# A gated attention block with routed experts on one core: loads in order of use, ScalarE's copies ahead of the weights, and a third expert block in flight

## The chip, the cores and the metric

One core of a Trainium2 chip runs the whole program. The metric is the device time of one execution, in microseconds. TensorE (PE) multiplies and transposes, VectorE (DVE), ScalarE (ACT) and GpSimd (POOL) work elementwise, SyncE (SP) only issues DMAs here; ScalarE and POOL issue some too. TensorE writes into eight PSUM banks, which the code calls bank[0] to bank[7].

## The reference

```
x = x + tanh(g_xattn) * xattn(ctx, ctx, layernorm(x))     # x, ctx: (8, 128, 256)
x = x + tanh(g_ffn) * ffn(layernorm(x))

xattn(k, v, q): 16 heads of 8 channels, L = 256
  kv[i, j, l] = k[i, l] * v[j, l]
  out[j, l] = sum_i (causal_conv(kv, ssm_kernel) + kv * D)[i, j, l] * q[i, l]
ffn(x): 1024 rows of 256, 8 experts of 256 -> 512 -> 256
  route = sigmoid(x @ router_w); each row goes to its best expert only
  out = (silu(x @ gate_w[e]) * (x @ up_w[e])) @ down_w[e] * max_prob
```

All inputs and the output are float32.

## The kernel before

The kernel is written by hand: each engine has one straight program, and semaphores order them. The order of the calls in an engine's program is the order in which it works.

**Loads.** x and ctx come as eight blocks of 128 rows by 256 (two heads of all eight batches each), ctx from SP's queue, x half from ScalarE's and half from SP's. The convolution filter goes padded to DRAM (L458) and comes back as Toeplitz matrices, toep, two to four heads a load (L293, L463). SP then loads the weights of eight experts, 24 pieces of 512 KB in four groups (L303).

**Heads.** Work on x and ctx is in four groups of four heads. TensorE transposes keys (turn_k) and normalised queries (turn_q); ScalarE copies them out (copy_k, copy_q), normalises x (normalise_x, needing VectorE's shift) and takes square roots (root). For each head h, POOL multiplies (products, L360) into a ring of four heads, TensorE convolves (convolve, three matmuls, L954 to L956), VectorE multiplies with the query (multiply, L660 to L666) and sums (reduce, L676). Behind each group TensorE transposes the sums (turn_att, L970), VectorE adds them to x (add_x, L686), TensorE transposes the result x2 (turn_x2, L984), ScalarE copies it (copy_x2T, L512) and TensorE forms the router's logits (L993).

**Weight pieces.** Each float32 piece becomes two float16 halves, high and low. ScalarE makes high (L505), and POOL or VectorE makes low as the difference (split_low, L367, L812); for POOL's pieces ScalarE also scales the whole piece first (scale, L489). Piece q's halves are written where piece q-4 lay, or a Toeplitz group for the first four, so high(q) waits for the low half of q-4, or for a convolution. POOL_SPLITS lists POOL's seven pieces in order; POOL does three of them among its products.

**Routing.** From z (L734) to store (L799) VectorE works out each row's place in blocks of 128 rows with one expert each, up to 15 blocks. TensorE has a few small matmuls there and filler: keep_busy(n) issues n matmuls of 512 float32 columns (L888), warm(n) n of 128 (L927); both multiply data that nobody uses. A float32 matmul stands as two records in the trace.

**Experts.** POOL gathers block s's rows (L387) and sends its results (L396), each an indirect DMA; from block 5 on a gather is queued behind the send of five blocks earlier. For block s: VectorE normalises (L806), TensorE transposes (turn_x, L1059), ScalarE and VectorE make high and low of it (copy_xT L540, low_xT L817), TensorE multiplies with gate and up (gate_up, L1074), ScalarE applies silu (L545), VectorE multiplies (gated, L830), TensorE transposes (turn_h, L1095), copy_hT (L551) and low_hT (L823) make halves, TensorE multiplies with down, and VectorE combines (L839). The function one(s) of each engine is one step; finish is the last. Steps 1 to 6 also split two weight pieces each. In this input 11 blocks have rows.

## Time and profile before

| | us |
|---|---|
| median of 3 runs | 156.59 |
| the three runs | 158.34, 156.59, 152.87 |
| the profiled execution | 153.0 |
| its span | 151.0 |
| TensorE busy | 122.5 (81%) |
| VectorE busy | 107.5 (71%) |
| POOL busy | 75.7 (50%) |
| ScalarE busy | 68.2 (45%) |
| mean granted TensorE clock | 0.93 |

The span runs from the first to the last instruction of the profiled execution. Busy shares are means over the whole span. The stages lie at about 0 to 67 us (heads), 67 to 83 (routing) and 83 to 151 (experts). A granted clock of 1.00 is 2.4 GHz and 0.50 is 1.2 GHz.

### The profile page before, as it was taken

Reading aid. Unit: us, or ns where it says so; the run is one execution under the profiler, and the core shown is the slowest. Engines: PE = TensorE matmul, PEld = TensorE weight load, DVE = VectorE, ACT = ScalarE, POOL = GpSimd, SP = SyncE. Lnnn points to the kernel's source line nnn. Section 1 sums busy time; section 2 is a strip of 40 time slices with the busy share of each in tenths; the row PEclk is TensorE's granted clock in tenths of the full one; section 3 lists DMA queues with packets and bytes.
Section 4 is the critical chain, followed back from the end, with each engine's and each line's share of the span. In section 5 each row is a group of like instructions: output and inputs, shape, how many; then the busy total and the mean of one; then the engine's idle time right before and its main releaser. Section 6 shows DMA issues by size and latency. Waiting matters only on the chain.

```text
span 151.0 us, 2210 instructions
## 1 busy us (share of the span) xinstructions
PE 122.5 (81%) x590; PEld 76.6 (51%) x591; DVE 107.5 (71%) x228; ACT 68.2 (45%) x115; POOL 75.7 (50%) x80
## 2 busy tenths in 40 slices
PE   5908997996999679669669867999999989993830
PEld 5806553444555355564334334766677656661520
DVE  0456279999899996980578878999999955551320
ACT  0516433087988900610690255678666633221300
POOL 6299288675549999960000742065444652202040
PEclk9985799999999999955956999999999999999998
DMA  3999999999997000000042231012112103010010
GB/s 92 283 240 288 390 408 410 409 412 405 408 409 297 15 0 0 0 4 0 0 176 105 53 88 35 2 37 70 39 40 64 52 24 73 1 39 29 4 39 4
DMA packets 9629, 20.57 MB, mean 136 GB/s; under 512 B 1677, under 2 KB 5808, under 8 KB 9488
## 3 DMA queue, kind: packets, MB, share of 16 engines
q1 hardware_dynamic: 7184, 17.05, 29.9%
q0 software_dynamic: 1056, 2.51, 6.0%
q10 hardware_dynamic: 1376, 0.84, 2.1%
q8 instruction: 7, 0.11, 0.3%
q14 instruction: 6, 0.05, 0.1%
HBM read 18.26 MB, written 2.53 MB: 138 GB/s over the span
## 4 chain that ended last, share of the span: by engine, by line
PE 26%; issue 22%; DVE 20%; POOL 16%; ACT 5%; DMA 5%; ACTq 3%; POOLq 0%; DVEq 0%
POOL out_dram L396 6%; PE banks L888 6%; PE banks L1074 5%; POOL ring L360 4%; DVE att L676 4%; POOL xcs L387 3%; PE banks L954 3%; DVE store_w L812 3%; POOL store_w L367 3%; PE banks L955 3%; DMA kpad_dram<-kpad 3%; PE banks L956 3%; ACT xcs L452 2%; DMA xcs<-rows_dram,fetch 2%; DVE ring L660 2%
## 5 line engine op out<-in xcount | busy, mean ns | idle before, releaser
L1074 PE MATMUL banks<-store_w,ring 128*128 x264 | 46.5, 326 | 5.3 <-issue 2.5
L360 POOL TENSOR_TENSOR ring<-kT 128x440 f32<-128x440 f32 x32 | 33.9, 1095 | 12.0 <-PE banks L956 9.0
L1074 PEld LDWEIGHTS banks<-store_w,ring 128*128 128x128 f16 x264 | 25.1, 98 | 21.0 <-issue 6.8
L505 ACT ACTIVATE store_w<-store_w 128x1024 f16<-128x1024 f32 x24 | 24.7, 1049 | 15.3 <-POOL store_w L367 9.2
L396 POOL DMA_INDIRECT out_dram<-ring,store x11 | 11.1, 1005 | 35.1 <-DVE ring L839 35.1
L387 POOL DMA_INDIRECT xcs<-rows_dram,fetch x11 | 13.6, 1233 | 21.1 <-DVE miss L787 16.4
L812 DVE SCALAR_TENSOR_TENSOR store_w<-store_w 128x1024 f16<-128x1024 f32 x17 | 20.6, 1219 | 0.0
L676 DVE TENSOR_REDUCE att<-ring 128x128 f32<-128x1024 f32 x16 | 19.3, 1209 | 0.0
L954 PE MATMUL banks<-ring,store_w 128*128 128x416 f32 x32 | 15.1, 556 | 3.6 <-POOL ring L360 1.4
L367 POOL TENSOR_TENSOR store_w<-store_w 128x1024 f16<-128x1024 f32 x7 | 15.0, 2175 | 2.8 <-ACT store_w L505 2.8
L660 DVE TENSOR_TENSOR ring<-banks,qT 128x512 f32<-128x512 f32 x16 | 11.0, 685 | 5.7 <-PE banks L956 5.7
L955 PE MATMUL banks<-ring,store_w 128*128 128x416 f32 x32 | 14.5, 536 | 0.0
L956 PE MATMUL banks<-ring,store_w 128*128 128x416 f32 x32 | 14.1, 521 | 0.0
L888 PE MATMUL banks<-qT,ident 128*128 128x512 f32 x20 | 13.7, 832 | 0.0
L830 DVE SCALAR_TENSOR_TENSOR ring<-banks,ring 128x512 f32<-128x512 f32 x11 | 7.6, 688 | 8.5 <-PE banks L1074 8.5
L551 ACT ACTIVATE ring<-banks 128x512 f16<-128x512 f32 x10 | 6.0, 597 | 14.2 <-PE banks L1095 14.2
L901 PE MATMUL banks<-ident,xcs 128*128 128x128 f32 x32 | 5.9, 316 | 4.7 <-ACT xcs L452 4.3
L545 ACT ACTIVATE ring<-banks 128x512 f32<-128x512 f32 x11 | 6.5, 593 | 7.2 <-PE banks L1074 7.1
L956 PEld LDWEIGHTS banks<-ring,store_w 128*128 128x128 f32 x32 | 6.4, 199 | 5.5 <-issue 5.5
L955 PEld LDWEIGHTS banks<-ring,store_w 128*128 128x128 f32 x32 | 6.4, 199 | 5.5 <-issue 5.5
L666 DVE TENSOR_TENSOR ring<-banks,qT 128x384 f32<-128x384 f32 x16 | 8.8, 550 | 0.0
L823 DVE SCALAR_TENSOR_TENSOR ring<-banks,ring 128x512 f16<-128x512 f32 x10 | 6.9, 692 | 2.3 <-ACT ring L551 2.2
(116 smaller groups left out, 152.3 us busy)
## 6 DMA issues: line engine op xcount, KB each, us to landing
store_w<-in_L_ffn_gate_w_dram SPq DMA_DIRECT2D x8, 512.0 KB, 12.4
store_w<-in_L_ffn_up_w_dram SPq DMA_DIRECT2D x8, 512.0 KB, 13.1
store_w<-in_L_ffn_down_w_dram SPq DMA_DIRECT2D x8, 512.0 KB, 14.0
store_w<-kpad_dram SPq DMA_DIRECT2D x3, 512.0 KB, 8.6
rows_dram<-xcs SPq DMA_DIRECT2D x1, 1036.0 KB, 3.9
xcs<-in_ctx_dram SPq DMA_DIRECT2D x8, 128.0 KB, 4.0
xcs<-in_x_dram ACTq DMA_DIRECT2D x4, 128.0 KB, 3.9
xcs<-in_x_dram SPq DMA_DIRECT2D x4, 128.0 KB, 3.6
```

Of the source, the lines that this page charges most:

```text
L360: nc.gpsimd.tensor_tensor(kv[:, u, a].rearrange("p (r n) -> p r n", r=APART), strided(k, 0, [(0, APART), (1, FIRSTS * B)]), strided(k, 0, ...
L367: nc.gpsimd.tensor_tensor(part(q, 1), whole(q), part(q, 0), ALU.subtract).then_inc(pool_low, 1)
L387: pool.indirect_dma_start(out=xb[:, s, :], out_offset=None, in_=rows_dram, in_offset=bass.IndirectOffsetOnAxis(ap=fetch[:, s:s + 1], axis= ...
L396: pool.indirect_dma_start(out=out, out_offset=bass.IndirectOffsetOnAxis(ap=store[:, s:s + 1], axis=0), in_=yo[:, s % 2, :], in_offset=None ...
L505: nc.scalar.activation(part(q, 0), whole(q), ACT.Copy, scale=1.0 if q in POOL_SPLITS else WSCALE).then_inc(high_made, 1)
L676: nc.vector.tensor_reduce(o, prod[:, u].rearrange("p i a n o -> p a n i o"), AX.XY, ALU.add).then_inc(att_made, 1)
L812: nc.vector.scalar_tensor_tensor(out=part(q, 1), in0=whole(q), scalar=WSCALE, in1=part(q, 0), op0=ALU.mult, op1=ALU.subtract).then_inc(dve ...
L888: nc.tensor.matmul(bank[into][:, :], ident[:, :], data.rearrange("p a l -> p (a l)"), start=True, stop=True)
L954: nc.tensor.matmul(bank[2 * par][:, LEFT * B:NP], toep[:, h, P:L], cols[0], start=True, stop=True)
L955: nc.tensor.matmul(bank[2 * par + 1][:, LEFT * B:NP], toep[:, h, 0:P], cols[0], start=True, stop=False)
L956: nc.tensor.matmul(bank[2 * par + 1][:, LEFT * B:NP], toep[:, h, P:L], cols[1], start=False, stop=True).then_inc(conv_done[u], 1)
L1074: mm = nc.tensor.matmul(out, x_parts[:, x_low, k * P:k * P + P], w.rearrange("p o n -> p (o n)"), start=first, stop=(k == chunks - 1 and x ...
```

## The change

- SP issues all loads of x and ctx, two blocks of each in turn. ScalarE issues both Toeplitz loads of the first four heads, and the loads of the two gates later.
- ScalarE: tanh ahead of the normalisation of groups 2 and 3; copies of those groups' queries ahead of all scale and high; scale and high in another order. The rstd and shift of groups 2 and 3 on VectorE one head earlier.
- POOL's seven pieces are 0, 4, 1, 5, 8, 2, 6 instead of 0, 1, 4, 2, 5, 6, 3; the first split goes ahead of head 11.
- TensorE: key transpositions one convolution later, warm(6) before the first queries, warm(8) in place of keep_busy(2), keep_busy(5) for 4, warm(6) before block 0's products; turn_x(1) and turn_x(2) between gate and up.
- VectorE copies the last piece of x2T, and makes a third count, n_more[2], for a semaphore value.
- Experts: in step s an engine does turn_h, copy_hT, low_hT, down and combine for block s-2 instead of s-1; finish ends three blocks instead of two, the last but one down going to bank[0] or bank[1].

```diff
@@ -47,7 +47,7 @@
-    POOL_SPLITS = (0, 1, 4, 2, 5, 6, 3)
+    POOL_SPLITS = (0, 4, 1, 5, 8, 2, 6)
...
@@ -278,26 +287,20 @@
         @block.sync
         def _(sp):
-            for i in range(BLOCKS):
-                sp.dma_start(cs[:, i, :], two_heads(ctx, i)).then_inc(ctx_in[i // 2], 16)
-            for i in range(BLOCKS // 2, BLOCKS):
...
-            def toep_from(h0, h1, arrived):
-                sp.dma_start(toep[:, h0:h1, :],
-                             bass.AP(kpad_dram.tensor, h0 * (P + L), [[1, P], [P + L, h1 - h0], [1, L]])
-                             ).then_inc(arrived, 16)
-
+            for t in range(GROUPS):
+                for i in (2 * t, 2 * t + 1):
+                    sp.dma_start(cs[:, i, :], two_heads(ctx, i)).then_inc(ctx_in[t], 16)
+                for i in (2 * t, 2 * t + 1):
+                    sp.dma_start(xrow[:, i, 0:L], two_heads(x, i)).then_inc(x_in[t], 16)
             sp.wait_ge(kpad_out, 16)
-            toep_from(TR // 2, TR, toep_in[0])
             for t in range(1, GROUPS):
-                toep_from(t * TR, t * TR + TR, toep_in[t])
...
@@ -366,19 +369,20 @@
-            for h in range(12):
+            for h in range(11):
                 products(h)
             split_low(0)
+            products(11)
             products(12)
+            split_low(4)
+            products(13)
             split_low(1)
-            products(13)
-            split_low(4)
             products(14)
             products(15)
+            split_low(5)
+            split_low(8)
             split_low(2)
-            split_low(5)
             split_low(6)
-            split_low(3)
...
@@ -424,8 +428,6 @@
         def _(act):
             act.dma_start(conv_k[:, :], conv_kernel).then_inc(conv_in, 16)
             act.dma_start(skip[:, :], conv_skip.rearrange("(h o) -> h o", o=1)).then_inc(conv_in, 16)
-            for i in range(BLOCKS // 2):
-                act.dma_start(xrow[:, i, 0:L], two_heads(x, i)).then_inc(x_in[i // 2], 16)
             act.wait_ge(consts_step, 1)
...
@@ -460,29 +462,23 @@
             act.wait_ge(kpad_out, 16)
-            act.dma_start(toep[:, 0:TR // 2, :],
-                          bass.AP(kpad_dram.tensor, 0, [[1, P], [P + L, TR // 2], [1, L]])).then_inc(toep_first, 16)
-            act.dma_start(gates[:, 0:1], g_xattn.partition_broadcast(P)).then_inc(gates_in, 16)
-            act.dma_start(gates[:, 1:2], g_ffn.partition_broadcast(P)).then_inc(gates_in, 16)
+            act.dma_start(toep[:, 0:TR // 2, :], toeplitz(0, TR // 2)).then_inc(toep_first, 16)
+            act.dma_start(toep[:, TR // 2:TR, :], toeplitz(TR // 2, TR // 2)).then_inc(toep_in[0], 16)
             root(0)
             normalise_x(0)
             act.wait_ge(q_turned, 1)
             keep_heads(copy, Q_BANK[0][0], qT, 0, TR // 2, qT_first)
             copy_k(1)
             root(1)
+            act.dma_start(gates[:, 0:1], g_xattn.partition_broadcast(P)).then_inc(gates_in, 16)
+            act.dma_start(gates[:, 1:2], g_ffn.partition_broadcast(P)).then_inc(gates_in, 16)
             normalise_x(1)
             copy_k(2)
             copy_k(3)
             copy_q(1)
             root(2)
-            normalise_x(2)
-            copy_q(2)
-            normalise_x(3)
-            copy_q(3)
             act.wait_ge(gates_in, 32)
             nc.scalar.activation(tanhs[:, :], gates[:, :], ACT.Tanh).then_inc(tanh_made, 1)
-
-            nc.scalar.activation(spare[:, :], std[:, 0, 0:1], ACT.Sqrt)
...
@@ -512,27 +508,35 @@
-            for q in POOL_SPLITS[:4]:
-                scale(q)
+            normalise_x(2)
+            normalise_x(3)
+            copy_q(2)
+            copy_q(3)
+            scale(0)
             high(0)
+            scale(4)
+            high(4)
+
+            nc.scalar.activation(spare[:, :], std[:, 0, 0:1], ACT.Sqrt)
+            scale(1)
+            scale(5)
+            copy_x2T(0)
             high(1)
-            high(4)
-            copy_x2T(0)
-            for q in POOL_SPLITS[4:]:
-                scale(q)
+            scale(8)
+            scale(2)
+            scale(6)
+            high(5)
+            high(8)
+            copy_x2T(1)
             high(2)
-            copy_x2T(1)
-            high(5)
             high(6)
-            high(3)
             copy_x2T(2)
             copy_x2T(3)
             root(3)
-            copy_x2T(4)
             act.wait_ge(z_made, 1)
             nc.scalar.activation(enz[:, :, :], z[:, :, :], ACT.Exp, scale=-1.0).then_inc(enz_made, 1)
-            for q in range(7, EARLY + 2):
+            for q in DVE_SPLITS[:3]:
                 high(q)
             def copy_xT(s, par):
@@ -552,7 +556,8 @@
-                copy_hT(s - 1, 1 - par)
+                if s > 1:
+                    copy_hT(s - 2, par)
                 if split:
                     high(s * 2 + EARLY)
                 silu(s, par)
...
@@ -560,9 +565,10 @@
                     high(s * 2 + EARLY + 1)
                 copy_xT(s + 1, 1 - par)
-            def finish(s, par):
+            def finish(s, par, turns):
+                copy_hT(s - 2, par)
+                silu(s, par)
                 copy_hT(s - 1, 1 - par)
-                silu(s, par)
                 for i in range(2):
                     act.wait_ge(last_turned, i + 1)
@@ -571,6 +577,8 @@
                                          scale=HSCALE).then_inc(last_high, 1)
             copy_xT(0, 0)
+            for q in DVE_SPLITS[3:5]:
+                high(q)
             silu(0, 0)
             copy_xT(1, 1)
             act.wait_ge(experts_made, 1)
...
@@ -627,12 +635,12 @@
-            dve.wait_ge(k_turned, 2)
-            keep_heads(nc.vector.tensor_copy, K_BANK[0][1], kT, TR // 2, TR // 2, kT_second)
             dve.wait_ge(x_in[0], 32)
             link(row_stats(0, 0, 2))
             link(row_means(0, 0, 2))
             spread(0, 0, 2)
+            dve.wait_ge(k_turned, 2)
+            keep_heads(nc.vector.tensor_copy, K_BANK[0][1], kT, TR // 2, TR // 2, kT_second)
             inverse(0, 0, 2, 1)
...
@@ -705,7 +713,7 @@
                     spread(0, 4, BLOCKS)
-                if h == 2:
+                if h == 1:
...
@@ -720,6 +728,9 @@
             spread(1, 0, BLOCKS)
+            dve.wait_ge(x2_turned, 5)
+            nc.vector.tensor_copy(x2T[:, 7, :, :].rearrange("p k c -> p (k c)"),
+                                  bank[X2_BANK[4]][:, KD * P:2 * KD * P]).then_inc(x2T_last, 1)
...
-                nc.vector.tensor_reduce(n_more[:, :], cmpp[:, :, :], AX.X, ALU.add)
+                nc.vector.tensor_reduce(n_more[:, 0:2], cmpp[:, :, :], AX.X, ALU.add)
+                nc.vector.tensor_reduce(n_more[:, 2:3], cmpp[:, 1, 1:TURNS - 1], AX.X, ALU.add)
...
@@ -831,30 +843,33 @@
             def one(s, par, split=False):
-                low_hT(s - 1, 1 - par)
                 normalise(s + 1, 1 - par, (s + par) * 8 + 16)
+                if s > 1:
+                    low_hT(s - 2, par)
                 if split:
                     split_low(s * 2 + EARLY)
+                low_xT(s + 1, 1 - par)
                 gated(s, par)
-                low_xT(s + 1, 1 - par)
                 if split:
                     split_low(s * 2 + EARLY + 1)
-                combine(s - 1, 1 - par, None if isinstance(s, int) and s < 3 else (s - 1 - (1 - par)) * 8)
-
-            def finish(s, par):
+                if s > 1:
+                    combine(s - 2, par, None if s < 4 else (s - 2 - par) * 8, y_bank(par))
+
+            def finish(s, par, turns):
+                low_hT(s - 2, par)
+                gated(s, par)
                 low_hT(s - 1, 1 - par)
-                gated(s, par)
-                combine(s - 1, 1 - par, (s - 1 - (1 - par)) * 8)
+                combine(s - 2, par, turns * 16, y_bank(par))
                 for i in range(2):
                     dve.wait_ge(last_high, i + 1)
                     nc.vector.scalar_tensor_tensor(out=hT[:, par, 1, i * F // 2:(i + 1) * F // 2],
@@ -862,20 +877,21 @@
                                                    scalar=HSCALE,
                                                    in1=hT[:, par, 0, i * F // 2:(i + 1) * F // 2],
                                                    op0=ALU.mult, op1=ALU.subtract).then_inc(last_low, 1)
-                combine(s, par, (s - par) * 8)
-
+                combine(s - 1, 1 - par, (s - 1 - (1 - par)) * 8, bank[1 - par][:, 0:L])
+                combine(s, par, (s - par) * 8, y_bank(par))
+
+            split_low(3)
             split_low(7)
-            split_low(8)
             normalise(0, 0, 16)
             low_xT(0, 0)
             normalise(1, 1, 16)
             split_low(9)
             split_low(10)
+            low_xT(1, 1)
             gated(0, 0)
-            low_xT(1, 1)
             split_low(11)
             dve.wait_ge(experts_made, 1)
-            steps(dve, one, finish)
+            steps(dve, one, finish, with_turns=True)
         @block.tensor
...
@@ -938,6 +954,7 @@
             turn_k(1)
+            warm(6)
             turn_q(0)
...
@@ -995,12 +1015,12 @@
             convolve(0)
+            convolve(1)
             turn_k(2)
-            convolve(1)
+            convolve(2)
             turn_k(3)
-            convolve(2)
+            convolve(3)
...
@@ -1024,9 +1044,9 @@
             turn_x2(2)
+            warm(8)
             turn_x2(3)
             logits(2)
-            keep_busy(2, some_q)
             turn_att(4)
             logits(3)
             turn_x2(4)
...
@@ -1051,7 +1071,7 @@
             mm.then_inc(slots_done, 1)
-            keep_busy(4, some_q)
+            keep_busy(5, some_q)
...
                 pe.wait_ge(xT_low, s + 1)
                 product(bank[par][:, :], xT[:, par], e * 3, KD, F).then_inc(gate_done, 1)
+                between()
                 product(bank[2 + par][:, :], xT[:, par], e * 3 + 1, KD, F).then_inc(up_done, 1)
             def turn_h(s, par):
...
@@ -1098,42 +1119,51 @@
+                    turn_x(s + 1, 1 - par)
+                else:
+                    gate_up(s, par, lambda: turn_x(s + 1, 1 - par))
+                if s > 1:
+                    down(s - 2, par, None)
+
+            def finish(s, par, turns):
+                turn_h(s - 2, par)
+                gate_up(s, par)
                 turn_h(s - 1, 1 - par)
-                gate_up(s, par)
-                turn_x(s + 1, 1 - par)
-                down(s - 1, 1 - par)
-
-            def finish(s, par):
-                turn_h(s - 1, 1 - par)
-                gate_up(s, par)
-                down(s - 1, 1 - par)
+                down(s - 2, par, None)
                 turn_last_h(s, par)
-                down(s, par, last=True)
+                down(s - 1, 1 - par, bank[1 - par][:, 0:L])
+                down(s, par, None, last=True)
             pe.wait_ge(experts_made, 1)
             turn_x(0, 0)
-            gate_up(0, 0)
-            turn_x(1, 1)
+            warm(6)
+            gate_up(0, 0, lambda: turn_x(1, 1))
             steps(pe, one, finish)
```

**VectorE where the expert stage begins.** In these rows L812 (L824 after the change) is a low half, L806 (L818) normalises, L817 (L829) and L830 (L842) are low_xT and gated. Before:

```order
L812 SCALAR_TENSOR_TENSOR store_w<-store_w 128x1024 x2
L806 TENSOR_SCALAR ring<-xcs 128x256
L817 SCALAR_TENSOR_TENSOR ring<-banks,ring 128x256
L806 TENSOR_SCALAR ring<-xcs 128x256
L812 SCALAR_TENSOR_TENSOR store_w<-store_w 128x1024 x2
L830 SCALAR_TENSOR_TENSOR ring<-banks,ring 128x512
L817 SCALAR_TENSOR_TENSOR ring<-banks,ring 128x256
L812 SCALAR_TENSOR_TENSOR store_w<-store_w 128x1024
```

and after the change:

```order
L824 SCALAR_TENSOR_TENSOR store_w<-store_w 128x1024 x2
L818 TENSOR_SCALAR ring<-xcs 128x256
L829 SCALAR_TENSOR_TENSOR ring<-banks,ring 128x256
L818 TENSOR_SCALAR ring<-xcs 128x256
L824 SCALAR_TENSOR_TENSOR store_w<-store_w 128x1024 x2
L829 SCALAR_TENSOR_TENSOR ring<-banks,ring 128x256
L842 SCALAR_TENSOR_TENSOR ring<-banks,ring 128x512
L824 SCALAR_TENSOR_TENSOR store_w<-store_w 128x1024
```

The first two low halves were pieces 7 and 8 and are now 3 and 7; low_xT(1) now stands ahead of gated(0).

**TensorE where the heads end.** L993 (L1013) are logits, L970 (L987) transposes attention sums, L984 (L1001) transposes x2, L888 (L904) is keep_busy and L943 is warm. Before:

```order
L993 MATMUL banks<-wrc,kT 128x8 x4
L970 MATMUL banks<-ident,att 128x128 x2
L984 MATMUL banks<-ident,xcs 128x128 x6
L993 MATMUL banks<-wrc,kT 128x8 x4
L888 MATMUL banks<-qT,ident 128x512 x2
L970 MATMUL banks<-ident,att 128x128 x2
L993 MATMUL banks<-wrc,kT 128x8 x2
L984 MATMUL banks<-ident,xcs 128x128 x2
L993 MATMUL banks<-wrc,kT 128x8 x2
L888 MATMUL banks<-qT,ident 128x512
```

and after the change:

```order
L1013 MATMUL banks<-wrc,kT 128x8 x4
L987 MATMUL banks<-ident,att 128x128 x2
L1001 MATMUL banks<-ident,xcs 128x128 x4
L943 MATMUL banks<-ident 128x128 x8
L1001 MATMUL banks<-ident,xcs 128x128 x2
L1013 MATMUL banks<-wrc,kT 128x8 x4
L987 MATMUL banks<-ident,att 128x128 x2
L1013 MATMUL banks<-wrc,kT 128x8 x2
L1001 MATMUL banks<-ident,xcs 128x128 x2
L1013 MATMUL banks<-wrc,kT 128x8 x2
L904 MATMUL banks<-qT,ident 128x512
```

The two matmuls of 512 columns between logits and the last attention transposition are gone, and eight of 128 columns stand between the two transpositions of x2.

**VectorE in step 2 of the experts.** L823 (L835) is low_hT, L839 (L851) combine. Before:

```order
L823 SCALAR_TENSOR_TENSOR ring<-banks,ring 128x512
L806 TENSOR_SCALAR ring<-xcs 128x256
L812 SCALAR_TENSOR_TENSOR store_w<-store_w 128x1024
L830 SCALAR_TENSOR_TENSOR ring<-banks,ring 128x512
L817 SCALAR_TENSOR_TENSOR ring<-banks,ring 128x256
L812 SCALAR_TENSOR_TENSOR store_w<-store_w 128x1024
L839 SCALAR_TENSOR_TENSOR ring<-banks,xcs 128x256
```

and after the change:

```order
L818 TENSOR_SCALAR ring<-xcs 128x256
L835 SCALAR_TENSOR_TENSOR ring<-banks,ring 128x512
L824 SCALAR_TENSOR_TENSOR store_w<-store_w 128x1024
L829 SCALAR_TENSOR_TENSOR ring<-banks,ring 128x256
L842 SCALAR_TENSOR_TENSOR ring<-banks,ring 128x512
L824 SCALAR_TENSOR_TENSOR store_w<-store_w 128x1024
L851 SCALAR_TENSOR_TENSOR ring<-banks,xcs 128x256
```

Normalise now comes first, low_hT and combine are those of block 0 instead of block 1, and low_xT stands ahead of gated.

## Rows read from the trace of the kernel before

**Rows 1.** The page, section 2: granted clock in 40 slices of 3.8 us, tenths of full.

```profile
PEclk9985799999999999955956999999999999999998
```

**Rows 2.** Timeline: start us, us, engine, line, operation [idle before <- what ended it].

```profile
0.82 5.16 SPq L288 DMA_DIRECT2D xcs<-in_ctx_dram  x8
...
3.91 0.14 DVE L587 TENSOR_TENSOR kpad<-conv_k,skip 16x1 f32<-16x1 f32 x1
...
4.54 0.47 ACTq L458 DMA_DIRECT2D kpad_dram<-kpad  x1
...
10.05 0.20 ACT L435 ACTIVATE std<-std 128x2 f32<-128x2 f32 x1 [3.58 <-issue]
```

**Rows 3.** Timeline of TensorE: convolutions 0 and 1, then the first attention transposition.

```profile
13.62 1.73 PE L954 MATMUL banks<-ring,store_w 128*128 128x416 f32 x2
...
16.53 1.15 PE L956 MATMUL banks<-ring,store_w 128*128 128x416 f32 x2
...
19.36 0.86 PE L956 MATMUL banks<-ring,store_w 128*128 128x416 f32 x2
...
36.02 0.63 PE L970 MATMUL banks<-ident,att 128*128 128x128 f32 x4 [1.27 <-ACT qT L438]
```

**Rows 4.** Timeline of VectorE: four waits in the heads and before routing.

```profile
17.80 0.69 DVE L660 TENSOR_TENSOR ring<-banks,qT 128x512 f32<-128x512 f32 x1 [2.72 <-PE banks L956]
...
38.78 0.69 DVE L660 TENSOR_TENSOR ring<-banks,qT 128x512 f32<-128x512 f32 x1 [0.61 <-PE banks L956]
...
58.79 0.69 DVE L660 TENSOR_TENSOR ring<-banks,qT 128x512 f32<-128x512 f32 x1 [1.25 <-PE banks L956]
...
71.77 0.48 DVE L686 SCALAR_TENSOR_TENSOR xcs<-banks,tanhs,xcs 128x256 f32<-128x256 f32 x1 [4.34 <-PE banks L970]
```

**Rows 5.** Chain of waits that ended last: start us, us, engine, what.

```profile
67.62 3.61 PE banks L888 x4
...
77.45 4.99 PE banks L888 x6
...
83.20 2.91 DMA xcs<-rows_dram,fetch
```

**Rows 6.** Timeline of VectorE and ScalarE around the first splits behind the routing.

```profile
81.45 0.28 DVE L773 TENSOR_TENSOR at_blk<-at_blk,token 128x120 f16<-128x120 f16 x1
...
83.74 2.35 DVE L812 SCALAR_TENSOR_TENSOR store_w<-store_w 128x1024 f16<-128x1024 f32 x2
...
85.05 1.06 ACT L505 ACTIVATE store_w<-store_w 128x1024 f16<-128x1024 f32 x1 [6.04 <-DVE store_w L812]
```

**Rows 7.** Timeline of VectorE: first operation of two successive expert blocks.

```profile
98.29 0.69 DVE L823 SCALAR_TENSOR_TENSOR ring<-banks,ring 128x512 f16<-128x512 f32 x1
...
102.94 0.69 DVE L823 SCALAR_TENSOR_TENSOR ring<-banks,ring 128x512 f16<-128x512 f32 x1
```

**Rows 8.** Timeline of POOL in one expert block: a send, then the gather behind it.

```profile
103.20 1.02 POOL L396 DMA_INDIRECT out_dram<-ring,store  x1 [1.89 <-DVE ring L839]
...
104.52 1.43 POOL L387 DMA_INDIRECT xcs<-rows_dram,fetch  x1 [0.30 <-issue]
```

**Rows 9.** All of L387 between 98 and 125 us: from issue to landing.

```profile
DMA to landing us min/median/max: 3.2/3.3/4.0
```

**Rows 10.** Timeline of TensorE from the gate and up products of block 7 on.

```profile
121.27 2.76 PE L1074 MATMUL banks<-store_w,ring 128*128 x12 [0.49 <-DVE store_w L812]
...
124.09 1.47 PE L1074 MATMUL banks<-store_w,ring 128*128 x12
...
125.40 0.64 PE L1095 MATMUL banks<-ident,ring 128*128 128x128 f32 x4
...
125.88 2.75 PE L1074 MATMUL banks<-store_w,ring 128*128 x12
...
138.48 4.06 PE L1074 MATMUL banks<-store_w,ring 128*128 x24 [2.33 <-issue]
...
144.02 1.50 PE L1074 MATMUL banks<-store_w,ring 128*128 x12 [1.00 <-DVE ring L860]
```

41 lines of the change are left out of this document (26 added, 15 removed).

## The prediction

> **What bounds the kernel now.** I read the page's slices first: the stages are unlike, and TensorE's granted clock falls towards half in slices 4 to 5, 18 to 19 and 21 to 22 [rows 1]. So I read the timeline by stage and looked at which wait ends last.
>
> *Heads, 0 to 67 us.* VectorE sets the pace. Its first product starts at 17.80, and until the heads end it stands only 0.61 us at 38.78 and 1.25 at 58.79 [rows 4] beside some tenths at the start. Blocking its start is the chain in front of the first convolution: DMA issues on ScalarE's queue, the store of the padded filter, the Toeplitz load, the first square root at 10.05 [rows 2], convolution 0 at 13.62 [rows 3].
> *Routing, 67 to 83 us.* VectorE stands 4.34 us at 71.77 until TensorE has transposed the last attention piece [rows 4]. The chain of waits says what TensorE did meanwhile: filler matmuls of L888, 3.61 us, at the low clock level [rows 5].
> *Experts, 86 to 146 us.* While weights are being split, VectorE needs 4.65 us a block (98.29 to 102.94) [rows 7]; TensorE needs 4.61 (121.27 to 125.88) [rows 10]. Later only TensorE is full. At the end it waits 2.33 us for its next instructions and 1.00 us for the last low half [rows 10].
>
> **The change part by part.** The sum is made on the profiled execution, span 151.0.
>
> 1. *Start of the heads: -1.2.* SP now issues all 16 loads; one costs 5.16/8 = 0.65 us. ScalarE loses four x loads, but its filter store at 4.54 also needs VectorE's copy, which ended at 4.05, so store and Toeplitz load come about 0.45 earlier; the two gate loads (L465, L466) leave the way of the root at 10.05 [rows 2]. The weights wait behind four more issues on SP, while one Toeplitz issue leaves: some 1.3 us later, and their first use is after 30 us, so I price that at nothing; if that cover were gone it would be 1.3. The transposition of ctx block 2 between convolutions 0 and 1 moves behind 1. Convolution 0 at about 13.1 and at the low level as now (from 13.62 to 17.68, where the next needed 2.26 until 20.22 [rows 3]) gives 1.2 at the second convolution. Bounds: -0.45 (the store alone) to -3.0 (the six new warm-up matmuls keep the clock high and 1.8 more comes).
> 2. *Queries of groups 2 and 3: -0.9.* Before, TensorE stood 1.27 us at 36.02 for ScalarE's last copy_q [rows 3], and VectorE 0.61 behind it [rows 4] and some 0.2 for tanh, whose table was loaded only then. Now shift comes one head earlier (about 2.4 us) and tanh lies in ScalarE's earlier idle time. Convolution 7 then ends just as VectorE reaches product 7. Bounds: -0.6 to -0.9.
> 3. *Splits among POOL's products: -1.25.* The wait at 58.79 came from product 14, which stood behind three splits. With the first split before head 11 and a start 2 us earlier, product 14 ends near 51 and is wanted near 55. What is late next there is high(0) at about 36, one POOL wait of 1.5 us, with 4 us in hand. Bounds: 0 to -1.25. Heads together: -3.35.
> 4. *Filler off the path: -3.85.* keep_busy(2) is gone; eight 128-column matmuls stand instead where TensorE waits for VectorE's sum before L984. Full removal is worth 4.34 [rows 4]; next in line are transposition and logits of block 6, which leave a wait of 0.05 us if the clock stays at the high level and 0.9 if it does not. I take 0.5. Bounds: -3.4 to -4.3.
> 5. *Last x2T piece on VectorE: -0.25.* It goes beside ScalarE's root, so ScalarE's next table load starts one copy sooner. The extra n_more reduction, under 0.2 us, is behind the fetch indices and costs nothing; the cover is the gather's 2.91 us [rows 5].
> 6. *Piece 3 moves from POOL to VectorE: +0.45.* ScalarE's high(7) overwrites the space of piece 3, so it now waits for VectorE's split_low(3). The pattern is in the trace: high(11) stood 6.04 us and started at 85.05, as split_low(7) ended [rows 6]. VectorE thus waits one ACTIVATE (1.06) between its two first splits, and normalise(0), which found its rows landed at 83.20 + 2.91 [rows 5] just as the splits ended [rows 6], comes 1.1 later. Two more highs and the Silu table load stand before silu(0), one more idle us. Against that, by the last split (the wait of gate_up(7) at 121.27 [rows 10]) VectorE has one low_hT and one combine less behind it, 1.07. Net about +0.45. Bounds: 0 to +1.5.
> 7. *The gather's loop: +0.75.* gather(s+4) is queued on POOL behind send(s-1), and combine now comes a block later. From combine to landed rows: 0.27 to the send, 1.02, 0.30 [rows 8], then 3.3 median to landing [rows 9], in all 4.9 us. Its user, normalise of three blocks on, now heads VectorE's block just one block later, 4.65 [rows 7]. So 0.25 a block in the three blocks before the last split. With the shortest landing, 3.2, it is 0.15 each, with the longest, 4.0, 0.95: bounds +0.4 to +2.9. As the Trainium skill's page "DMA: Bandwidth & Descriptors" has it (section "Anatomy of one DMA — SWDGE (gpsimd) path"), a transfer costs about 2.0 us plus its bytes over 436e3 per us; for 128 rows of 1036 bytes that is an estimate of 2.3 us, the loop would close in 3.9 us and this term would be 0, the sum 0.75 lower. The trace's 3.2 to 4.0 disagrees, and I go by it.
> 8. *One more block in flight at the end: +0.8.* At gate_up(7) TensorE has one transposition (0.48) and one down (1.31) more before it [rows 10], 1.8, and the 1.00 wait before the last down is filled. In the saturated middle it gains nothing: both engines are full. The 2.33 wait for instructions stays. Bounds: +0.4 to +1.8.
>
> Sum: -1.2 - 0.9 - 1.25 - 3.85 - 0.25 + 0.45 + 0.75 + 0.8 = -5.45, a span of 145.5. The profiled execution took 153.0, 2.0 around its span, so 147.5. It was near the fastest of three runs (152.87, 156.59, 158.34). A new median lies rather above such an execution, by up to 3.6; I add 1.0: **148.5**.
>
> **The rivals.**
> A. *The clock stays high* at the start and in the routing. For: the new warm-up fills the idle time after 7.9 us, after which the level fell [rows 1], and at the low level three filler matmuls took 4.99 us until 82.44, 0.55 longer than VectorE needed (its last input for TensorE ended at 81.73 [rows 6]) [rows 5]. Against: TensorE still idles between groups. 145.5 - 1.8 - 0.55 - 0.4 is 142.7, the time 144.8 to 146.
> B. *The clock is low until the experts.* With keep_busy(2) gone TensorE idles more between 58 and 69 us, and the two falls after idle stretches in this trace speak for it [rows 1]. At the low level a filler record took 4.99/6 = 0.83; keep_busy(5) is ten, 8.3 us, where the stretch from 82.6 to the normalised rows (then at about 87.6) is 5.0. TensorE is 3.3 late: 150.8, with a median near 152. "TensorE: Matmul & The Clock Gate" of the Trainium skill (Part 1) has the throttled clock as the default which activity releases; by that rule taking filler away argues for this case and 3.3 us more.
> C. *The filler hid another wait.* If ScalarE's copies of x2T (high(2), high(6) and POOL's splits stand ahead of them) come late, term 4 is not gained: 151.4. Against: in the trace VectorE is done 4.3 us before the transposition.
> D. *Slower: the gather's loop opens.* Place: normalise in blocks 4 to 9. If landing took L, a block takes 1.6 + L. To be 2% slower than before the six blocks must lose 5.45 + 0.75 + 3.1 = 9.3 us, 1.55 each: from L = 4.6 on. At 5.0: 147.5 - 0.75 + 6 x 1.95 = 158.5. Against: 4.0 is the longest seen, with sends in the same queue [rows 8, 9].
>
> **How the numbers follow.** Forecast as summed 0.50, A 0.22, B 0.11, C 0.10, D 0.07. Range: low end 144, A with its lower bounds; high end 153.5, B or C with half of the spread of the runs shown. About 2% is what a measurement of this kernel can tell from no change. The forecast and A are faster, 0.72, and a part of B and C, 0.04 together: 0.76. Most of the rest of B and C, 0.16, is within 2%; slower is D and a little for sums of bad bounds: 0.08. The rest of the range's miss is D and the fastest tail of A.
>
> **What would show it.** Right: VectorE's first product near 16.6; no wait over 0.3 at products 7 and 14; no L888 between logits(2) and the last attention transposition, and VectorE's wait there under 1 us; a gap of one ACTIVATE between the first two splits after the routing; normalise(5) to (8) waiting on a DMA for 0.1 to 0.5 us each; three downs behind the last gate and up with no wait between. Wrong: waits of normalise above 1 us, turn_x(0) waiting for filler at PEclk 0.5, a first convolution no earlier than 13.6, or a Toeplitz load that lands late behind the x loads.

## The result and the profile after

The changed kernel takes **147.60 us** in the median of four runs (146.66 to 148.32), the kernel before 155.34 beside it on the same chip. The ratio is 0.961, 95% interval 0.950 to 0.973: faster, and inside the predicted range. The profiled execution took 147.88, its span is 146.1 (151.0 before). A second set of runs gave 147.75 against 156.38, ratio 0.947 (0.939 to 0.956). The medians are thus 7.7 to 8.6 us apart, while the two traces, and with them the rows below, differ by 4.9: the trace of before is of one of its fastest executions, at a mean clock of 0.93, and of its 27 later ones only three ran at that clock (153.1 to 154.0 us), the others at 0.88 to 0.91 (154.4 to 158.5). What those lost is in no trace that was kept.

The total came out near the sum, but two terms were far off in opposite directions, as the rows show. The page's clock row, as [rows 1]:

```profile
PEclk9999999999999999985699999999999999977996
```

The fall at the start (slices 3 to 5 of 40 before) is gone. Of the two around the routing (18 to 19 and 21 to 22 before) one is left (18 to 20), and one at the end (36 to 37) is new. VectorE's timeline, as [rows 4]:

```profile
14.57 0.69 DVE L668 TENSOR_TENSOR ring<-banks,qT 128x512 f32<-128x512 f32 x1 [2.33 <-PE banks L973]
...
16.59 0.69 DVE L668 TENSOR_TENSOR ring<-banks,qT 128x512 f32<-128x512 f32 x1 [0.67 <-PE banks L973]
...
34.73 0.69 DVE L668 TENSOR_TENSOR ring<-banks,qT 128x512 f32<-128x512 f32 x1 [0.55 <-PE banks L973]
...
53.41 0.67 DVE L668 TENSOR_TENSOR ring<-banks,qT 128x512 f32<-128x512 f32 x1
...
61.95 0.45 DVE L694 SCALAR_TENSOR_TENSOR xcs<-banks,tanhs,xcs 128x256 f32<-128x256 f32 x1
```

The last row started at 71.77 before and waited 4.34; now it comes 9.82 earlier with no wait. Of that, 3.67 was there at the second product (20.26 before), 4.05 at product 7, 5.38 at product 14. ScalarE's queue and TensorE at the start, as [rows 2, 3]:

```profile
3.95 0.32 ACTq L460 DMA_DIRECT2D kpad_dram<-kpad  x1
...
6.35 0.42 ACTq L465 DMA_DIRECT2D store_w<-kpad_dram  x1
...
12.10 0.96 PE L971 MATMUL banks<-ring,store_w 128*128 128x416 f32 x2 [1.76 <-DMA store_w<-kpad_dram]
12.90 0.86 PE L972 MATMUL banks<-ring,store_w 128*128 128x416 f32 x2
```

The Toeplitz load is issued when the filter's store has landed: 6.35 - 3.95 is 2.4 us, 4.0 before (store issued at 4.54, load at 8.54). Convolution 0 starts 1.52 earlier, and at 0.86 for two records it runs at 2.4 GHz throughout.

VectorE at the entry of the experts and in two later blocks, as [rows 6, 7]:

```profile
76.00 1.23 DVE L824 SCALAR_TENSOR_TENSOR store_w<-store_w 128x1024 f16<-128x1024 f32 x1 [1.18 <-ACT store_w L501]
77.14 0.40 DVE L818 TENSOR_SCALAR ring<-xcs 128x256 f32<-128x256 f32 x1
...
99.55 0.44 DVE L818 TENSOR_SCALAR ring<-xcs 128x256 f32<-128x256 f32 x1 [0.97 <-DMA xcs<-rows_dram,fetch]
...
119.27 0.41 DVE L818 TENSOR_SCALAR ring<-xcs 128x256 f32<-128x256 f32 x1 [1.06 <-DMA xcs<-rows_dram,fetch]
```

The last two rows are normalise of blocks 5 and 9. The forecast wait of one ACTIVATE between the first two splits is there, 1.18, and later normalise waits for gathers. Landing of the gathers (L391) between 94 and 125 us, as [rows 9]:

```profile
DMA to landing us min/median/max: 2.9/3.5/4.1
```

The end on TensorE, as [rows 10]:

```profile
125.39 1.47 PE L1094 MATMUL banks<-store_w,ring 128*128 x12
129.18 0.84 PE L1116 MATMUL banks<-ident,ring 128*128 128x128 f32 x4 [2.31 <-issue]
130.36 4.10 PE L1094 MATMUL banks<-store_w,ring 128*128 x12 [0.34 <-issue]
134.30 0.63 PE L1116 MATMUL banks<-ident,ring 128*128 128x128 f32 x4
134.77 1.47 PE L1094 MATMUL banks<-store_w,ring 128*128 x12
136.43 0.72 PE L1124 MATMUL banks<-ident,ring 128*128 128x128 f32 x4 [0.19 <-DVE ring L835]
137.33 1.50 PE L1094 MATMUL banks<-store_w,ring 128*128 x12 [0.18 <-issue]
139.03 1.50 PE L1094 MATMUL banks<-store_w,ring 128*128 x12 [0.21 <-issue]
```

Behind the wait of 2.31 the last gate and up take 4.10 instead of 2.75: the clock has fallen. From their start to the last combine, 130.36 to 140.81, are 10.45 us, where 7.33 stood before (138.48 to 145.81).

### The profile page after: what moved, and what is told of

It reads as the page before. It is cut to its first block, busy times and chain, and to the rows that moved or that the text cites. A ratio compares the mean times of both kernels' runs of the same rounds, so it can differ in the third digit from the quotient of the medians.

```text
span 146.1 us, 2283 instructions
## 1 busy us (share of the span) xinstructions
PE 122.6 (84%) x628; PEld 78.2 (54%) x629; DVE 107.0 (73%) x230; ACT 67.9 (46%) x114; POOL 75.9 (52%) x80
## 4 chain that ended last, share of the span: by engine, by line
DVE 35%; issue 21%; PE 14%; POOL 10%; DMA 10%; ACT 5%; DVEq 1%; ACTq 1%; POOLq 0%
DVE att L684 8%; POOL out_dram L400 7%; DVE store_w L824 5%; DVE ring L668 5%; DMA store_w<-kpad_dram 4%; DVE ring L674 4%; PE banks L904 3%; POOL xcs L391 3%; DVE stats L609 3%; PE banks L971 3%; DMA xcs<-rows_dram,fetch 3%; PE banks L973 2%; PE banks L972 2%; ACT store_w L501 2%; DVE ring L671 2%
## 5 line engine op out<-in xcount | busy, mean ns | idle before, releaser
L1094 PE MATMUL banks<-store_w,ring 128*128 x264 | 48.3, 332 | 3.3 <-DVE store_w L824 1.2
L1094 PEld LDWEIGHTS banks<-store_w,ring 128*128 128x128 f16 x264 | 25.8, 99 | 19.6 <-issue 6.4
L391 POOL DMA_INDIRECT xcs<-rows_dram,fetch x11 | 13.8, 1257 | 17.2 <-DVE miss L798 12.6
L824 DVE SCALAR_TENSOR_TENSOR store_w<-store_w 128x1024 f16<-128x1024 f32 x17 | 20.6, 1214 | 1.2 <-ACT store_w L501 1.2
L971 PE MATMUL banks<-ring,store_w 128*128 128x416 f32 x32 | 14.4, 530 | 3.0 <-DMA store_w<-kpad_dram 1.8
L973 PE MATMUL banks<-ring,store_w 128*128 128x416 f32 x32 | 13.8, 512 | 0.0
L972 PE MATMUL banks<-ring,store_w 128*128 128x416 f32 x32 | 13.8, 512 | 0.0
L943 PE MATMUL banks<-ident 128*128 128x128 f32 x60 | 9.6, 323 | 1.7 <-POOL ident L323 1.7
L904 PE MATMUL banks<-qT,ident 128*128 128x512 f32 x18 | 11.0, 757 | 0.0
L842 DVE SCALAR_TENSOR_TENSOR ring<-banks,ring 128x512 f32<-128x512 f32 x11 | 7.5, 682 | 3.7 <-PE banks L1094 3.7
L943 PEld LDWEIGHTS banks<-ident 128*128 128x128 f32 x60 | 9.1, 238 | 1.4 <-POOL ident L323 1.4
L829 DVE SCALAR_TENSOR_TENSOR ring<-banks,ring 128x256 f16<-128x256 f32 x11 | 4.6, 420 | 6.8 <-ACT ring L544 6.8
L835 DVE SCALAR_TENSOR_TENSOR ring<-banks,ring 128x512 f16<-128x512 f32 x10 | 6.8, 683 | 3.6 <-ACT ring L555 3.6
L973 PEld LDWEIGHTS banks<-ring,store_w 128*128 128x128 f32 x32 | 6.1, 190 | 5.1 <-issue 5.1
```

What stands on the lines that cost most here:

```text
L391: pool.indirect_dma_start(out=xb[:, s, :], out_offset=None, in_=rows_dram, in_offset=bass.IndirectOffsetOnAxis(ap=fetch[:, s:s + 1], axis= ...
L824: nc.vector.scalar_tensor_tensor(out=part(q, 1), in0=whole(q), scalar=WSCALE, in1=part(q, 0), op0=ALU.mult, op1=ALU.subtract).then_inc(dve ...
L943: nc.tensor.matmul(bank[0][:, 0:P], ident[:, :], ident[:, :], start=True, stop=True)
L971: nc.tensor.matmul(bank[2 * par][:, LEFT * B:NP], toep[:, h, P:L], cols[0], start=True, stop=True)
L972: nc.tensor.matmul(bank[2 * par + 1][:, LEFT * B:NP], toep[:, h, 0:P], cols[0], start=True, stop=False)
L973: nc.tensor.matmul(bank[2 * par + 1][:, LEFT * B:NP], toep[:, h, P:L], cols[1], start=False, stop=True).then_inc(conv_done[u], 1)
```

## The experiments

Each edit is against the changed kernel unless said otherwise, and each ratio against the kernel before on the same chip. They ask first for the price of the third block and of the branch at the end, then for the filler, then for the start.

**Two blocks in flight.** Every part of a step goes back to block s-1 on all engines, and with it what came with the third block: VectorE's low_xT stands behind gated again, TensorE's turn_x(2) behind both products of block 1, and VectorE doesn't load the third count. All else stays.

```diff
-                turn_h(s - 2, par)
...
+                turn_h(s - 1, 1 - par)
                 gate_up(s, par)
                 turn_x(s + 1, 1 - par)
-                down(s - 2, par, None)
+                down(s - 1, 1 - par, None)
```

> The changed kernel with the expert steps of the kernel before: turn_h, copy_hT, low_hT, down and combine for block s-1, two blocks at the end. All the rest (loads, heads, routing, pieces, the order ahead of step 1) stays changed. Theory 1, the third block in flight is a loss: from the first normalise to the end of the span the trace of before has 64.9 us and that of the changed kernel 69.0; of these 4.1 some 3.3 come back (the gather has a whole block more, one down less at the end), 1.0 stays with the first splits. Span about 142.8, time 144.5. Theory 2, the loss lies in the jump to the last step and in a low clock there, which this edit leaves: time 147, within 0.7 of the changed kernel.

Measured 145.62 (145.24 to 146.2), ratio 0.938 (0.928 to 0.948), span 144.0: 2 us faster than the changed kernel, and between the two theories (144.5 and 147). The third block costs time; no normalise waits for a gather here. The end still waits, longer than the changed kernel's, and the clock falls there (24 records take 5.58, where the kernel before took 4.06):

```profile
128.67 0.74 PE L1111 MATMUL banks<-ident,ring 128*128 128x128 f32 x4 [3.04 <-issue]
129.86 5.58 PE L1089 MATMUL banks<-store_w,ring 128*128 x24 [0.44 <-issue]
```

**Gathers one block ahead.** POOL starts five gathers instead of four before the first send.

```diff
-            for s in range(4):
+            for s in range(5):
                 gather(s)
...
-                if_there(gather, s + 4)
+                if_there(gather, s + 5)
```

> The changed kernel with every gather one place further ahead on POOL: five gathers at the start, then gather(s+5) ahead of send(s). Theory 1, the gather's loop costs what VectorE waits for DMAs in the trace up to the last split, 0.97 + 0.18 + 0.22 us: block 7's gate product starts 1.2 to 1.4 us earlier, no normalise waits for a DMA, time about 146.4. Theory 2, TensorE would be the limit there anyway: the waits go, and the time moves by less than 0.4.

Measured 145.95 (145.64 to 147.13), ratio 0.939 (0.931 to 0.948). This is theory 1, a little under its 1.2 to 1.4: all of normalise's DMA waits are gone, and from gate and up of block 2 (89.67) to block 7 (113.96) are 24.29 us, where the changed kernel took 25.43: the closed loop costs 1.14 us there. The rest of the totals can't be set against each other: this execution lost 2 us at the start to a clock fall (below) and had none at the end.

**Both of these together.** Two blocks in flight and the gathers ahead.

> The changed kernel with two blocks in flight and gathers one block earlier in POOL's queue. Theory 1 (the third block's cost is the closed gather loop and the order at the start and end of the experts): with two blocks in flight no normalise waits for a gather already, so the earlier gather adds nothing: 145.2 to 146.2 us, as with two blocks alone (145.62). Theory 2 (the two gains are separate and add up): 144.0 to 144.8 us.

Measured 146.38 (146.17 to 146.69), ratio 0.952 (0.944 to 0.961). Nothing is added to two blocks alone: with two in flight the loop has slack. It is 0.2 above theory 1's band, with a wait of 3.06 at the end.

**No branch.** The eleven blocks that this input has are written out; the If around blocks 9 and 10 and the two variants of finish are gone. It serves for this input only.

```diff
-            for s in range(1, 2 * SURE + 1):
+            for s in range(1, 10):
                 one(s, s % 2, EARLY + 2 * s < PIECES)
-            on_from(2 * SURE + 1)
-            with eng.If(evens > odds):
-                finish(odds * 2 + 2, 0, odds)
-            with eng.If(odds > evens - 1):
-                finish(odds * 2 + 1, 1, earlier)
+            finish(10, 0, 4)
```

> The changed kernel with its steps written out for the 11 blocks of this input, without any comparison or jump from step 7 on. Theory 1, TensorE's 2.31 us of idle time before the last step is the jump (its next instructions are not there), and the low clock behind it follows from that idle time: both go, the last gate and up take 2.75 instead of 4.10 us, about 3.7 us less, time 144.0. Theory 2, the idle time is a wait for data that the profile does not show: it stays, time 147.5.

Measured 142.20 (two runs, 142.17 and 142.23), ratio 0.916 (0.904 to 0.928), span 140.5: 5.4 us less than the changed kernel, more than either theory said. The wait ahead of the last step is gone and the clock stays high:

```profile
124.53 1.47 PE L1090 MATMUL banks<-store_w,ring 128*128 x12
125.84 0.64 PE L1112 MATMUL banks<-ident,ring 128*128 128x128 f32 x4
126.32 2.75 PE L1090 MATMUL banks<-store_w,ring 128*128 x12
```

Gate and up of block 7 to those of block 10 take 13.83 (112.49 to 126.32) instead of 17.00, from there to the last combine 8.91 (to 135.23) instead of 10.45: 4.7 us behind the branch. The rest is the start, second product at 15.42.

**Two blocks, no branch.** Both edits.

> The changed kernel with both edits that were tried singly: expert steps with two blocks in flight as before, and the eleven blocks of this input written out, without the branch to a last step. Theory 1 (the third block costs TensorE work of order and gathers, some 1.5 us, whatever the branch): 140.0 to 141.0, below the 142.2 of three blocks without the branch. Theory 2 (the third block costs only because of what the branch does at the end; without it, it gains or is even): 142.0 to 143.5.

Measured **139.92** (139.78 to 142.9), ratio 0.895 (0.888 to 0.902), span 138.1, the fastest of all, 0.1 below theory 1's band. So the third block, with the order that came with it, costs 2.3 us without the branch too. Start and routing agree with the kernel above to 0.01 (exp at 64.07 and 64.06), so the rows can be subtracted:

```profile
111.42 2.76 PE L1085 MATMUL banks<-store_w,ring 128*128 x12 [0.54 <-issue]
...
125.70 4.06 PE L1085 MATMUL banks<-store_w,ring 128*128 x24
129.60 0.64 PE L1114 MATMUL banks<-ident,ring 128*128 128x128 f32 x4
131.25 1.50 PE L1085 MATMUL banks<-store_w,ring 128*128 x12 [1.01 <-DVE ring L867]
```

Gate and up of block 7 start 1.07 earlier than with three (112.49). Until block 10 three in flight win 0.45 back (13.83 against 14.28 us). From there to the last combine three need 8.91, two 7.08 (125.70 to 132.78), 1.83 more: the transposition and the down that were put off take 2.18 here with their gap, other gaps 0.36, and the wait of 1.01 that they fill gives 0.71 back. 1.07 - 0.45 + 1.83 is 2.45, the whole difference (135.23 - 132.78).

**The filler back.** keep_busy(2) ahead of the last attention transposition instead of warm(8).

```diff
-            warm(8)
             turn_x2(3)
             logits(2)
+            keep_busy(2, some_q)
```

> The changed kernel with the two filler matmuls of 512 columns back between logits and the last attention transposition, and without the eight small ones. Theory 1, they stood on the path: VectorE waits again before its last sum, 2.0 us if the clock is at the high level there (four records of 0.45) and 3.6 if it is low; time 149.5 to 152. Theory 2, a later wait covers them: under 0.7 us.

Measured 149.3 (two runs, 149.22 and 149.39), ratio 0.962 (0.949 to 0.974), 0.2 below theory 1's band. VectorE's wait is back to the hundredth, more than the 3.6 that theory 1 had for the low clock:

```profile
65.62 0.48 DVE L694 SCALAR_TENSOR_TENSOR xcs<-banks,tanhs,xcs 128x256 f32<-128x256 f32 x1 [4.34 <-PE banks L987]
```

Against the second run of the changed kernel, whose product 15 starts at the same time (55.68 and 55.69), exp comes 4.24 later (68.54 and 64.30). At the last combine only 1.4 to 1.8 us of it were left; what gave the rest back is shown with the warm-up experiments below.

**The filler alone, on the kernel before.** The same edit the other way, with nothing else changed.

> The kernel before with one edit: keep_busy(2) behind logits(2) goes, and warm(8) stands ahead of turn_x2(3). Theory 1 (that filler alone held VectorE's 4.34 us wait): the wait falls to under 1 us, the last sum into x2 comes 3.4 to 4.4 us earlier than 71.77, and the time falls by 3.0 to 4.3 us, a ratio of 0.972 to 0.981. Theory 2 (without the other edits the wait moves to ScalarE's copies or the clock falls in the routing and the filler there runs late): the time falls by under 1.5 us.

Measured 153.0 (151.18 to 154.03), ratio 0.973 (0.962 to 0.983). The wait is gone:

```profile
68.29 0.45 DVE L686 SCALAR_TENSOR_TENSOR xcs<-banks,tanhs,xcs 128x256 f32<-128x256 f32 x1
```

3.48 before the 71.77 of [rows 4], though this execution's product 15 came 0.94 later: 4.4 us. In the rows filler is the largest single term (the start is 3.67), and up to the last sum it needs no other edit. At the end this kernel waits 3.29 behind the branch, where the kernel before waited 2.33, and the 24 records behind it take 6.44 instead of 4.06, at the low clock. That eats the whole gain in this pair of traces: exp comes 3.38 earlier, and both spans are 151.0. The 3.4 us between the medians (156.38 and 153.0) agrees with theory 1, but these two traces don't show it.

**No warm-up before the first queries.** warm(6) goes.

```diff
             turn_k(1)
-            warm(6)
             turn_q(0)
```

> The changed kernel without the six warm-up matmuls ahead of the first queries. Theory 1 (they keep the clock up, which is 1.8 us of the 3.67 gained at VectorE's second product): the granted clock falls near 10 us as it did before, convolutions 0 and 1 need more than 4.1 us, VectorE's second product comes at 18.2 to 18.5 instead of 16.59, and the time is 1.5 to 2.0 us above the changed kernel's. Theory 2 (the earlier Toeplitz load and the shorter idle time are enough to keep the clock up): second product at 16.3 to 16.8, time the same within 0.5 us.

Measured 147.11 (146.72 to 148.16), ratio 0.943 (0.936 to 0.951): no slower than the changed kernel beside it (147.75). But the rows don't say what theory 2 said:

```profile
11.39 1.76 PE L970 MATMUL banks<-ring,store_w 128*128 128x416 f32 x2 [0.31 <-DMA store_w<-kpad_dram]
12.94 1.59 PE L971 MATMUL banks<-ring,store_w 128*128 128x416 f32 x2
...
128.82 0.60 PE L1093 MATMUL banks<-store_w,ring 128*128 x2
130.57 2.33 PE L1093 MATMUL banks<-store_w,ring 128*128 x10 [1.15 <-issue]
```

The convolution runs at 1.59 for two records, 1.2 GHz, VectorE's second product comes at 18.14 against 15.78, and exp 2.33 later. All of theory 1's loss is there, and 3.0 us came back at the end: a wait of 1.15 in the middle of gate and up, and no low clock, where the second run of the changed kernel waited 2.46 and 0.31 and then took 4.07 for gate and up. The kernel with the filler back also had its last wait there, 1.32. Both programs of TensorE are 616 matmul records long, the changed kernel's 628. That led to the next two.

**Same start, old length.** warm(6) is gone at the start, and warm(8) ahead of turn_x2(3) is warm(14): 628 records again.

> The changed kernel with six warm-up matmuls moved from ahead of the first queries to the eight ahead of turn_x2(3): TensorE's program is as long as the changed kernel's, the start is that of the kernel without them. Theory 1 (where the code of the last step lies in memory decides how long TensorE waits behind the branch, and a program 12 matmul records shorter happened to make it short): the start loses 2.0 to 2.4 us, and the wait behind the branch is 2.1 to 2.5 us at the first transposition of the last step, as in the changed kernel; 149 to 150.3 us. Theory 2 (the tail depends on when things happen, not on the length of the code): a wait of 1.2 to 1.3 us in the middle of gate and up, 146.5 to 147.5 us.

Measured 150.39 (148.97 to 150.98), ratio 0.975 (0.963 to 0.987). Theory 1, 0.1 above its band: the start lost 2.57 (second product at 18.35), and the end is the changed kernel's again.

```profile
131.72 0.74 PE L1115 MATMUL banks<-ident,ring 128*128 128x128 f32 x4 [2.46 <-issue]
132.83 4.35 PE L1093 MATMUL banks<-store_w,ring 128*128 x12 [0.37 <-issue]
```

**Old start, short length.** warm(6) stays, and warm(8) is warm(2): 616 records.

```diff
-            warm(8)
+            warm(2)
             turn_x2(3)
```

> The changed kernel with warm(2) in place of warm(8) ahead of turn_x2(3), warm(6) at the start kept: 12 matmul records fewer. Theory 1 (code position): the start is as early as in the changed kernel, and the wait behind the branch is 1.1 to 1.4 us with two matmul records of gate_up already done; no low clock there; 144.0 to 145.3 us. Theory 2 (code length does not matter): wait of 2.1 to 2.5 us ahead of the transposition, 147 to 148.5 us.

Measured 145.98 (145.65 to 148.53), ratio 0.949 (0.937 to 0.961). Second product at 15.52, and the end:

```profile
127.82 0.60 PE L1094 MATMUL banks<-store_w,ring 128*128 x2
129.77 2.33 PE L1094 MATMUL banks<-store_w,ring 128*128 x10 [1.35 <-issue]
```

Theory 1 again, 0.7 above its band: with less filler the clock fell before the routing (slices 17 to 20 of 40 at half), and exp came 0.93 later, which I had not allowed for. The four kernels make a square: whatever the start, 628 records end in a wait of 2.3 to 2.5 ahead of the transposition (2.1 to 2.8 over all five such executions with three blocks in flight) and 616 in one of 1.15 to 1.35 two records into gate and up (three executions). When TensorE arrives does not decide it; the length of its program does, at the two lengths that were tried. The length alone does not give the amount, though. With the steps of before, 590 records wait 2.33 and 602 wait 3.29; with two blocks in flight the traces have 628 records too, in other steps, and wait 3.04 and 3.06. That the wait is a fetch of code lying far ahead is my reading, and not shown: the page's instruction queue q8 moved 0.13 MB in 8 packets, 16 KB each, and 0.10 MB in 6 where the blocks are written out, but no row shows which instructions a packet holds.

**x from ScalarE's queue.** The x loads of groups 0 and 1 are issued by ScalarE ahead of the filter's store, as before the change. SP's order goes back with them (not in the cut below): all eight ctx loads, then the x loads of groups 2 and 3.

```diff
+            for i in range(BLOCKS // 2):
+                act.dma_start(xrow[:, i, 0:L], two_heads(x, i)).then_inc(x_in[i // 2], 16)
             act.wait_ge(consts_step, 1)
```

> The changed kernel with the x loads of groups 0 and 1 issued by ScalarE ahead of the filter's store again, as in the kernel before. Theory 1 (the one queue brings the filter's store and the Toeplitz load forward, which is the rest of the 3.67 us at the start): store and Toeplitz load come 0.6 to 1.3 us later, convolution 0 starts at 12.7 to 13.6, VectorE's second product comes 0.8 to 1.5 us later, time +0.8 to +1.5. Theory 2 (the wait for the Toeplitz load is set by the load's own time beside other transfers): time within 0.5 us.

Measured 154.95 (153.19 to 155.68), ratio 1.002 (0.995 to 1.009): seven us, the whole gain. Both theories were far too small.

```profile
4.54 0.47 ACTq L462 DMA_DIRECT2D kpad_dram<-kpad  x1
...
9.41 0.48 ACTq L467 DMA_DIRECT2D store_w<-kpad_dram  x1
...
10.49 0.20 ACT L439 ACTIVATE std<-std 128x2 f32<-128x2 f32 x1 [3.75 <-issue]
...
15.10 1.75 PE L973 MATMUL banks<-ring,store_w 128*128 128x416 f32 x2 [1.77 <-DMA store_w<-kpad_dram]
```

The store of 24 KB is issued 0.54 later than in the second run of the changed kernel and lands in 4.9 us instead of 2.3, with four x loads of 128 KB before it in ScalarE's queue. The router's weights behind it (8 KB) also take 4.8 instead of 2.6, while the filter's load ahead of the x loads takes 1.8 here and 1.6 to 1.8 in the kernels without them. The place in the queue fits this; but the same four loads also add to the transfers under way when the store is issued, and no run holds the two apart. ScalarE waits for the store with its square root behind the wait, so root, normalised queries, convolution 0 (15.10 against 11.29) and the clock all follow, and the second product comes at 22.60 instead of 15.78.

This is more than the change itself had gained there, 3.67. The kernel before issues the same loads in the same order, with the store at 4.54 too, and has its second product at 20.26, 2.34 earlier: here the store lands 0.87 later, convolution 0 starts 0.61 later after the Toeplitz load's issue (5.69 instead of 5.08), and the low clock lasts longer, 0.86. Why the rest of the changed kernel makes that start worse stays open. So seven us are the price of this order in the changed kernel, and not what the order gained.

## Why the prediction came out right

The predicted span was 145.5 and the time of this execution 147.5; measured were 146.1 and 147.88. For the median 1.0 was added, 148.5; it is 147.60, below the profiled execution, so that 1.0 did not come. The sum itself was luck: two wrong terms of some 2.4 us each cancelled, and three smaller ones partly did.

1. *Start, -1.2: measured -3.67, beyond the bound of -3.0.* The step that failed is "store and Toeplitz load come about 0.45 earlier". It counted issue times only. The store also landed 1.6 us sooner (2.4 after its issue instead of 4.0), with no x load before it in its queue, and the Toeplitz load was issued 2.19 sooner; 0.67 of that went back, since convolution 0 started 5.75 after that issue instead of 5.08. The other part was the clock, which I had put into the bound and into rival A (whose other half, for the routing, did not come): warm(6) kept it high through both convolutions, and the experiment without it lost 2.36 at the second product. 1.52 (convolution 0 earlier) + 1.71 (it takes 2.47 instead of 4.18 until the first product) + 0.44 (the next one) is 3.67. The last of these lay in a wait that the prediction had read too small: it gave VectorE "some tenths at the start" behind the first product, and the second one had waited 1.11.
2. *Queries, -0.9: measured -0.4.* TensorE still waits 1.28 for ScalarE's copy_q ahead of L987, at 31.97, and VectorE keeps 0.55. Moving shift and tanh did not move the end of that copy enough.
3. *POOL's order, -1.25: measured -1.33.* No wait at product 14, and the foreseen wait of POOL for high(0), 1.47 at 33.94.
4. *Filler, -3.85: measured -4.4*, shown by putting it back (4.24 at exp) and by taking it alone (4.4 at the last sum). The residual of 0.5 that I left did not come. Rival C, that the filler hid another wait, is out. Rival B did not come to pass, but the routing's clock hung on filler all the same: with warm(2) it fell earlier and cost 0.93, and in the changed kernel it fell in the routing as before. "TensorE: Matmul & The Clock Gate" of the Trainium skill (Part 1) has the low clock as the default; the run with warm(2) agrees in direction (0.5 in slice 17 already, where the second run of the changed kernel had 0.8).
5. *Last x2T piece, -0.25: measured -0.3* (exp is 10.13 earlier, the addition 9.82).
6. *Piece 3, +0.45: about +0.6.* The shift fell from 10.22 at the gather's start to 9.0 at the first normalise (+1.2, as forecast), and was 9.6 again by gate and up of block 3.
7. *The gather's loop, +0.75: measured +1.7* in the rows from block 3 to block 7, of which 1.14 went when the gathers were issued a block ahead; the other 0.5 I can't assign. The landings were 2.9 to 4.1 in the stretch, 4.5 at most, so 0.25 a block from one median of 3.3 was too little; the longest waits, 0.97 at block 5 and 1.06 at block 9, came where a long landing met a full loop. The estimate of 2.3 us from the Trainium skill's page "DMA: Bandwidth & Descriptors" lies under the shortest of them. Rival D needed 4.6 in the median, and stays out.
8. *Third block, +0.8: measured +3.1.* Two steps failed. The extra transposition and down were priced at 1.8 and the filled wait at 1.0; without the branch they measured 2.18 and 0.71, with 0.36 of other gaps, 1.83 in all, and 1.77 here (3.12 less the clock's 1.35). And "the 2.33 wait for instructions stays" is true as well (2.31 + 0.34), but the clock fell in it this time: +1.35. I had read that wait as a constant of the kernel; it moves with the length of TensorE's program. Between block 7 and block 10, where I had said that the third block gains nothing, it gained 0.2 in the rows, and 0.45 without the branch.

Each term moved the way that was forecast, and the mechanism of filler, POOL's order, piece 3 and the gather's loop held; at the start it held in part. Of the marks of being right three failed: the first product came at 14.57 and not near 16.6, product 7 waited 0.55 and not under 0.3, and normalise(5) waited 0.97 and not under 0.5. One mark of being wrong was there too, a normalise that waits above 1 us (1.06, block 9). The sum was right to 0.6 us only because terms 1 and 4 missed by -2.5 and -0.55, and terms 8, 7 and 2 by +2.3, +0.95 and +0.5.

## What to carry to other kernels

A small transfer that a chain waits for should not be issued behind large ones: cost the bytes that are under way before it (4.0 to 4.9 us to land here, 2.2 to 2.7 without them), not only the issues. Ask of filler first what it delays, and keep it where the engine waits anyway. Ask of a deeper pipeline which idle time it fills; here TensorE was full, and it put work behind the last block and took slack out of the loop through the gather.

## What the runs showed of the hardware

- TensorE stands 1.15 to 3.3 us behind the data-dependent branch with nothing that the profile shows it waiting for, and the amount changed with the length of its program: with 616 matmul records 1.15 to 1.35 us and no clock fall, with 628 2.13 to 2.75 and another 0.31 to 0.67, and the clock fell behind it in four of five executions (gate and up 4.07 to 4.45 instead of 2.75). A measured difference of 1 or 2 us between two kernels that both branch may be this and nothing else. Writing the blocks out took 4.7 us away.
- At the start a small difference decides about the clock. The changed kernel stood 1.76 us ahead of convolution 0 and ran it at 2.4 GHz; the kernel with the gathers ahead, the same until then, stood 1.96, and the clock fell in that convolution:

```profile
12.29 1.06 PE L971 MATMUL banks<-ring,store_w 128*128 128x416 f32 x2 [1.96 <-DMA store_w<-kpad_dram]
13.15 1.59 PE L972 MATMUL banks<-ring,store_w 128*128 128x416 f32 x2
```

  Its second product came at 18.48, against 15.4 to 16.6 in the other kernels with that start. The length of that last wait alone does not decide: the kernel with x from ScalarE's queue stood 1.77 there and ran the convolution at 1.2 GHz (15.10 1.75). What does decide stays open; what it costs, some 2 us, is shown.
- From the issue of the Toeplitz load to convolution 0 passed 4.5 to 5.8 us in the profiled executions with the same start, and VectorE's second product moved with it.
